# A Mamba block with an FP4 feed-forward: the out projection in three fp32r passes, sums of the second norm moved, and a new order of work

**Profile.** One profiled execution on the slowest core, in us unless ns is written; L12 is line 12 of the kernel. 1 busy time (PEld: TensorE's weight loads), 2 busy tenths in 40 slices (PEclk: granted clock), 3 DMA queues, 4 the chain that ended last, 5 costly groups with the idle time before them and its releaser, 6 DMA issues.

```text
span 577.5 us, 10630 instructions
## 1 busy us (share of the span) xinstructions
PE 526.7 (91%) x3318; PEld 468.2 (81%) x3318; DVE 504.7 (87%) x1185; ACT 349.6 (61%) x788; POOL 275.1 (48%) x373
## 2 busy tenths in 40 slices
PE   1667778999999999999999999999999999999885
PEld 1455568879988898989988898889888998899774
DVE  5889897999799988998799979999899879888873
ACT  4367657755696448755785558745865577345331
POOL 1255535634465346634564345633763426644641
PEclk9976999999999999999999999999999999999997
DMA  7120210100000100010000100010000000000000
GB/s 277 54 80 20 73 38 1 46 2 8 12 20 19 56 19 19 19 54 13 20 10 19 56 20 19 19 56 20 19 10 18 21 10 20 20 27 11 20 11 27
DMA packets 16232, 18.55 MB, mean 32 GB/s; under 512 B 1584, under 2 KB 15536, under 8 KB 15920
## 3 DMA queue, kind: packets, MB, share of 16 engines
q1 hardware_dynamic: 16176, 17.87, 9.6%
HBM read 13.67 MB, written 4.19 MB: 31 GB/s over the span
## 4 chain that ended last, share of the span: by engine, by line
PE 75%; DVE 11%; issue 7%; ACT 6%; POOL 1%; ACTq 0%; DVEq 0%; POOLq 0%
PE ffn L481 18%; PE proj L392 13%; PE ffn L503 12%; PE tr L464 8%; PE proj L406 5%; PE y L448 4%; PE tr L456 2%; PE tr L488 2%; PE tr L423 2%; DVE u L1004 2%; PE tr L432 1%; PE tr L434 1%; PE tr L470 1%; ACT hq_hi L818 1%; PE y L450 1%
## 5 line engine op out<-in xcount | busy, mean ns | idle before, releaser
L1437 POOL TENSOR_TENSOR xq_sum<-xq_sum,xq_neg 128x256 f32<-128x256 f32 x44 | 36.6, 831 | 149.4 <-DVE xq_sum L1162 84.8
L812 ACT ACTIVATE sg<-ffn 128x256 f32<-128x256 f32 (+1 forms) x96 | 34.4, 359 | 89.4 <-PE ffn L481 89.2
L1431 POOL TENSOR_TENSOR hq_nrm<-hq_src,hq_inv 128x704 f32<-128x704 f32 x34 | 50.4, 1483 | 48.2 <-DVE hq_inv L1140 48.2
L1004 DVE SCALAR_TENSOR_TENSOR u<-proj,prm,u 128x511 f32<-128x511 f32 (+2 forms) x96 | 70.5, 734 | 2.1 <-ACT u L670 1.6
L1437 POOL TENSOR_TENSOR hq_sum<-hq_sum,hq_neg 128x704 f32<-128x704 f32 x34 | 48.0, 1411 | 35.6 <-DVE hq_sum L1162 35.6
L481 PE MATMUL ffn<-wgu_hi,xq_hi 128*128 128x512 f32 (+1 forms) x192 | 62.0, 404 | 0.8 <-DVE wd_lo L1190 0.8
L464 PE MATMUL tr<-wout_t,yg 128*128 128x256 f32 x256 | 61.0, 381 | 0.0
L392 PE MATMUL proj<-xn_hi,win_hi 128*128 128x512 f32 x128 | 45.4, 437 | 13.9 <-DVE u L1004 4.9
L481 PE MATMUL ffn<-wgu_hi,xq_lo 128*128 128x512 f32 (+1 forms) x192 | 56.5, 375 | 0.0
L481 PE MATMUL ffn<-wgu_lo,xq_hi 128*128 128x512 f32 (+1 forms) x192 | 56.4, 375 | 0.0
L464 PEld LDWEIGHTS tr<-wout_t,yg 128*128 128x128 f32 x256 | 46.2, 190 | 5.0
(11 more groups left out here) (167 smaller groups left out, 1540.8 us busy)
## 6 DMA issues: line engine op xcount, KB each, us to landing
xf<-in_x SPq DMA_DIRECT2D x8, 512.0 KB, 3.7
xr<-in_x SPq DMA_DIRECT2D x32, 128.0 KB, 2.1
out<-xr SPq DMA_DIRECT2D x32, 128.0 KB, 1.7
xq_src<-in_w_gu SPq DMA_DIRECT2D x12, 128.0 KB, 2.0
cst<-in_consts SPq DMA_DIRECT2D x1, 1176.0 KB, 6.4
u<-in_w_in_t SPq DMA_DIRECT2D x1, 1024.0 KB, 8.4
hq_src<-in_w_down SPq DMA_DIRECT2D x2, 352.0 KB, 5.8
wout_t<-in_w_out_t SPq DMA_DIRECT2D x1, 512.0 KB, 9.4
```

The costliest lines, as they stand in the source:

```text
L812: act.activation(sg[:, 256 * g:256 * g + GW[g]], ffn_b[g % 2][:, 0:GW[g]], ACT.Silu).then_inc(sg_set[g].sem, 1)
L1004: dve.scalar_tensor_tensor(dst, proj_b[b][:, 0:TILE - i], param("conv_w")[:, k:k + 1], dst, ALU.mult, ALU.add).then_inc(conv[m].sem, 1)
L1431: pool.tensor_tensor(qnrm[q][:], qsrc[q][:], qinv[q][:].unsqueeze(2).broadcast_to([P, QSH[q], BLK]), ALU.mult).then_inc(q_norm[q].sem, 1)
L1437: pool.tensor_tensor(qsum[q][:], qsum[q][:], qneg[q][:].unsqueeze(2).broadcast_to([P, QSH[q], BLK]), ALU.mult).then_inc(q_done[q].sem, 1)
```

**Old kernel.**

| what | value |
|---|---|
| time, median of 3 runs | 581.49 us (579.51 to 583.28) |
| the profiled execution's own time | 579.32 us |
| its span | 577.5 us |
| TensorE matmuls (PE) busy | 526.7 us, 91% |
| VectorE (DVE) busy | 504.7 us, 87% |
| ScalarE (ACT) busy | 349.6 us, 61% |
| GpSimd (POOL) busy | 275.1 us, 48% |
| mean granted TensorE clock | 0.975 of full |
| chain that ended last | PE 75%, DVE 11%, issue 7%, ACT 6%, POOL 1% |

**Reference program.**

```python
# x = x + attn(layernorm(x)); x = x + ffn(layernorm(x))
xz = x @ W_in.T                        # 256 -> 2*512
xi, z = jnp.split(xz, 2, axis=-1)
xc = causal_conv(xi, conv_w, taps=4) + conv_b
u = silu(xc)
Bm, Cm = jnp.split(u @ W_x.T, 2, axis=-1)          # 16 states
delta = softplus(u @ W_dt.T + b_dt)
dA = exp(delta * -exp(A_log)); dB = delta * Bm
h = dA_t[:, None, :] * h + u_t[:, :, None] * dB_t[:, None, :]   # scan over the rows
y = einsum('ben,bn->be', h, c_t) + u * D
attn = (y * silu(z)) @ W_out.T                     # 512 -> 256

# fp4_linear: both operands quantised to FP4 in blocks of 16 (scale = max|.|/6), product in f32
hh = silu(fp4_linear(x, w_gate)) * fp4_linear(x, w_up)   # 256 -> 704
ffn = fp4_linear(hh, w_down)                             # 704 -> 256
```

**Change tried.**

- The out projection multiplies fp32r parts in three passes: yg_hi*wout_hi, yg_hi*wout_lo, yg_lo*wout_hi, 12 matmuls of 128x256 per chunk in place of 4 in fp32. ScalarE copies yg to yg_hi, VectorE subtracts to yg_lo. W_out is loaded into a part of gz[1] and split once by ScalarE and GpSimd.
- The second norm: the residual addition on VectorE also gives the row sum, ScalarE makes the negative mean and, by a Square activation with bias, the sum of squared deviations. VectorE's bn_stats and bn_aggr of the chunk go, and GpSimd has 3 small steps in place of 4. The sum isn't divided by 256: the factor 16 that this leaves out is put back where the quantisation scale is made (`scaled`).
- The identity matrix is loaded by itself, the other constants behind the first weights; constants that no step reads are not loaded.
- The events of the two halves of the normalised x are one event each instead of two.
- The order of steps within a slot is another on all engines, the slots of the weight pieces are given one by one, and the slot numbers are shifted by 6 (lags -16..-4 become -10..2).

```diff
-        wout_t = sb("wout_t", [P, ME, DM])
+        wout_hi = sb("wout_hi", [P, ME, DM], F32R)
+        wout_lo = sb("wout_lo", [P, ME, DM], F32R)
...
+        wout_raw = gz[1][:, 0:ME // 2, :].rearrange("p m (h n) -> p (m h) n", n=DM)
...
             sp.dma_start(prm[:], params).then_inc(params_in.sem, 16)
             sp.dma_start(xf[:], x_v[0]).then_inc(xf_in.sem, 16)
-            sp.dma_start(cst[:], consts).then_inc(consts_in.sem, 16)
+            sp.dma_start(ident, consts[:, 0:P]).then_inc(ident_in.sem, 16)
             sp.dma_start(win_raw, w_in_t).then_inc(win_in.sem, 16)
             sp.dma_start(qsrc["x"][:], w_gu_v[0]).then_inc(wx_in.sem, 16)
             sp.dma_start(qsrc["h"][:], w_down_v[0]).then_inc(wh_in.sem, 16)
+            sp.dma_start(cst[:, P:NLOAD], consts[:, P:NLOAD]).then_inc(consts_in.sem, 16)
             sp.dma_start(wbc_t[:], w_bc_t).then_inc(wproj_in.sem, 16)
-            sp.dma_start(wout_t[:], w_out_t).then_inc(wproj_in.sem, 16)
+            sp.dma_start(wout_raw, w_out_t).then_inc(wout_in.sem, 16)
...
             def chunk_out(k):
                 if k.n == 0:
-                    pe.wait_ge(*wproj_in.done(0))
-                pe.wait_ge(*yg_set.done(k.n))
-                for m in range(ME):
-                    last = pe.matmul(tr_b[1][:, 0:DM], yg[:, m, :], wout_t[:, m, :], start=m == 0, stop=m == ME - 1)
+                    pe.wait_ge(*wout_split.done(0))
+                pe.wait_ge(*yg_lo_set.done(k.n))
+                passes = [(yg_hi, wout_hi), (yg_hi, wout_lo), (yg_lo, wout_hi)]
+                for n, (v, w) in enumerate(passes):
+                    for m in range(ME):
+                        last = pe.matmul(tr_b[1][:, 0:DM], v[:, m, :], w[:, m, :], start=n == 0 and m == 0,
+                                         stop=n == len(passes) - 1 and m == ME - 1)
                 last.then_inc(o_ps.sem, 1)
...
+            def yg_high(k):
+                act.wait_ge(*yg_set.done(k.n))
+                act.activation(yg_hi[:], yg[:], ACT.Copy).then_inc(yg_hi_set.sem, 1)
...
+            def yg_low(k):
+                dve.wait_ge(*yg_hi_set.done(k.n))
+                dve.tensor_tensor(yg_lo[:], yg[:], yg_hi[:], ALU.subtract).then_inc(yg_lo_set.sem, 1)
...
+            def chunk_mean(k):
+                act.wait_ge(*x1_set.done(k.n))
+                act.activation(x1_mean[:, k.n:k.n + 1], x1_sum[:, k.n:k.n + 1], ACT.Copy, scale=-1.0 / DM).then_inc(mean_set.sem, 1)
+
+            def chunk_squares(k):
+
+                act.wait_ge(*mean_set.done(k.n))
+                if k.n:
+                    act.wait_ge(*stats[1].done(k.n - 1))
+                act.activation(squares[:], xr[k.j][:, k.c, :], ACT.Square, bias=x1_mean[:, k.n:k.n + 1],
+                               accum_out=x1_square[:, k.n:k.n + 1]).then_inc(stats[1].sem, 1)
...
             def residual(k):
                 dve.wait_ge(*o_ps.done(k.n))
                 dve.wait_ge(*xr_in[k.j][k.c].done(k.t // 2))
-                dve.tensor_tensor(xr[k.j][:, k.c, :], xr[k.j][:, k.c, :], tr_b[1][:, 0:DM], ALU.add).then_inc(x1_set.sem, 1)
-
-            def chunk_stats(k):
-                dve.wait_ge(*x1_set.done(k.n))
-                ln_stats(1, k.n, xr[k.j][:, k.c:k.c + 1, :])
+                dve.scalar_tensor_tensor(xr[k.j][:, k.c, :], tr_b[1][:, 0:DM], 1.0, xr[k.j][:, k.c, :], ALU.mult, ALU.add,
+                                         accum_out=x1_sum[:, k.n:k.n + 1]).then_inc(x1_set.sem, 1)
...
+            def chunk_scale(k):
+
+                pool.wait_ge(*stats[1].done(k.n))
+                if k.n:
+                    pool.wait_ge(*normed[1].done(k.n - 1))
+                pool.tensor_tensor(lnt[1][:, 0, :], x1_square[:, k.n:k.n + 1], ln_c[:, 3, 0:1], ALU.add).then_inc(lnfac[1].sem, 1)
+                pool.wait_ge(*lnfac[1].done(k.n, 1))
+                pool.tensor_tensor(lnt[1][:, 1, :], lnt[1][:, 0, :], ln_c[:, 1, 0:1], ALU.pow).then_inc(lnfac[1].sem, 1)
+                pool.wait_ge(*lnfac[1].done(k.n, 2))
+                pool.tensor_tensor(lnt[1][:, 3, :], x1_mean[:, k.n:k.n + 1], lnt[1][:, 1, :], ALU.mult).then_inc(lnfac[1].sem, 1)
```

More of the change, by code:

```diff
@@ L294, in build, with scaled @@
         w_taken = {"x": wx_ps, "h": wd_ps}
+        def scaled(q, n):
+            return NORM if q == "x" and n >= WX else 1.0
         def gu_place(i):
@@ L575, in step @@
-                if (k := chunk(s, -4)):
[L576 to L582, removed]
+                if (k := chunk(s, 2)):
+                    free(s, (h_mul[1], 0), (out_ready, 3))
+                    down(k)
@@ new lines, in step @@
+                if (k := chunk(s, 1)):
+                    gate(k, 1)
+                if (k := chunk(s, 1)):
+                    gate(k, 2)
+                if (t := tile(s, -6)):
+                    conv_tap(t, 2, 0)
+                if (k := chunk(s, 2)):
+                    negate("h", WH + k.n)
+                if s == -1:
+                    magnitude("x", 11)
+                if s == -2:
+                    negate("x", 9)
+                if s == -1:
+                    negate("x", 11)
@@ new lines, in step @@
+                if s == -1:
+                    gu_high(Piece(10))
+                if (k := chunk(s, -3)):
+                    copy_ut(k)
+                if s == -5:
+                    gu_high(Piece(1))
+                if (t := tile(s, -3)):
+                    weigh_u(t, 2)
+                if (t := tile(s, -3)):
+                    q0_high(t)
+                if s == -2:
+                    copy_down(Piece(0))
+                if s == -5:
+                    magnitude("x", 3)
+                if (t := tile(s, -4)):
@@ new lines, in step @@
+                if (k := chunk(s, -1)):
+                    chunk_norm(k)
+                if (t := tile(s, -5)):
+                    gate_z(t, 0, 0)
+                if s == -5:
+                    negate("x", 3)
+                if s == -4:
+                    magnitude("x", 5)
+                if (t := tile(s, -4)):
+                    repeat_d(t)
+                if (t := tile(s, -7)):
+                    keep_tail(t, 0, 0)
+                if s == -4:
+                    negate("x", 5)
@@ new lines, in step @@
+                if (k := chunk(s, -2)):
+                    chunk_squares(k)
+                if s == -3:
+                    negate("x", 8)
+                if s == -5:
+                    magnitude("x", 4)
+                if (t := tile(s, -3)):
+                    weigh_u(t, 1)
+                if s == -1:
+                    magnitude("h", 1)
+                if (t := tile(s, -4)):
+                    copy_c(t, 1)
+                if s == -4:
+                    magnitude("h", 0)
+                if s == -4:
+                    gu_high(Piece(4))
@@ new lines, in step @@
+                if (t := tile(s, -6)):
+                    keep_tail(t, 3, 1)
+                if s == -4:
+                    gu_high(Piece(5))
+                if (t := tile(s, -3)):
+                    weigh_u(t, 0)
+                if s == -1:
+                    gu_high(Piece(11))
+                if (t := tile(s, -4)):
+                    copy_db(t, 0)
+                if (k := chunk(s, 0)):
+                    gate(k, 0)
+                if s == -2:
+                    negate("x", 10)
@@ new lines, in step @@
+                if (k := chunk(s, 2)):
+                    copy_hq(k)
+                if (t := tile(s, -6)):
+                    conv_tap(t, 3, 1)
+                if (t := tile(s, -3)):
+                    weigh_u(t, 3)
+                if (k := chunk(s, -3)):
+                    state_high(k)
+                if (k := chunk(s, -1)):
+                    negate("x", WX + k.n)
+                if (k := chunk(s, -1)):
+                    magnitude("x", WX + k.n)
+                if (t := tile(s, -7)):
+                    keep_tail(t, 1, 1)
@@ L962, in _ @@
+                if s == -7:
+                    gu_high(Piece(0))
+                if (k := chunk(s, 1)):
+                    magnitude("h", WH + k.n)
+                if s == -2:
+                    gu_high(Piece(9))
+                if (t := tile(s, -4)):
+                    gate_z(t, 2, 0)
+                if s == -8:
+                    negate("x", 0)
             logs()
@@ new lines, in step @@
+                if (t := tile(s, -7)):
+                    convolve(t, 1, 1, 2)
+                if (k := chunk(s, 0)):
+                    gated(k, 1)
+                if (t := tile(s, -5)):
+                    bc_delta(t, 0)
+                if s == -5:
+                    w_scales("x", 5)
+                if s == -6:
+                    round_off("x", 2)
+                if s == -5:
+                    round_off("x", 4)
+                if s == -2:
+                    w_scales("x", 11)
@@ new lines, in step @@
+                if (t := tile(s, -8)):
+                    x_low(t, 0)
+                if (t := tile(s, -8)):
+                    x_low(t, 1)
+                if s == -3:
```

(191 more changed lines are left out.)

742 lines of the change are left out of this document (344 added, 398 removed).

**After the run.** The kernel now needs 2.6% more time.

The changed kernel takes 596.09 us (median of 4 runs, 594.36 to 599.98) against 581.55 us before (median of 4 runs): a ratio of 1.0261, 95% interval 1.0199 to 1.0322. It is slower by 2.6%, where 574 us, 1.3% faster, was forecast. The profiled execution took 596.88 us, its span is 595.1 us.

The account below looks back on a forecast made before the run. TensorE was taken to bound the kernel where the out projection runs, VectorE and waits the fill. Terms: 581.5 - 9.9 (matmuls) + 3 (waits) - 1 (fill) + 1 (tail) = about 574.5 us; predicted 574 us, range 563 to 588.

Parts of the forecast that it names:

- TensorE bounds the steady part, VectorE close behind: From 120 to 250 us, where the out projection runs, TensorE is busy 128.73 of 130 us, VectorE 119.69.
- The out projection gives back 0.31 us per chunk, 9.9 us in all: Out projection on TensorE: 1.73 us per chunk falls to 1.42; 32 chunks give 9.9 us, all on the path.
- The added steps on VectorE and ScalarE, 3.1 and 38 us: Work off TensorE: VectorE gets net 3.1 us more, ScalarE 38 us for a copy and a square, plus a small mean.
- 2 to 4 us of waits come back because VectorE has less slack: Steady part: VectorE has less slack and yg passes two engines before TensorE, so 2 to 4 us of gain return.
- 1 us won in the fill: Fill, 0 to 120 us: earlier identity and weight loads and rearranged weight pieces were put at 1 us of gain.
- The strongest way to the other side: Fuller VectorE and ScalarE: new order makes TensorE wait about 0.6 us per chunk, 19 in all, 590 us; slower: 0.15.
- The tail 1 us longer: Last chunk's tail: the extra steps make it about 1 us longer.

**Why the prediction was wrong.**

The main cause of the slowdown is the new order of the steps: it is enough by itself, and with it in place the new work changes the time by nothing that could be measured. With the old work (fp32 out projection, norm statistics on VectorE) in the new order and with the new loads, the kernel took 599.44 us, a ratio of 1.0282 (1.0237 to 1.0327) to the kernel before; the whole change has 1.0261 (1.0199 to 1.0322). The step of the prediction that failed is the price of the order: it put a gain of 1 us on it in the fill, and in the steady part only 2 to 4 us of waits, for another reason.

- **TensorE bounds the steady part, VectorE close behind: right for the kernel before.** There TensorE was busy for 128.73 of 130 us. In the changed kernel it is 124.56, and VectorE 123.45.
- **The out projection gives back 0.31 us per chunk, 9.9 us in all: right in size.** In the chain of waits it takes 1.41 to 1.50 us after the change and 1.73 us before. The time didn't follow, as the slots in which a tile's scan factors are made got longer by more: a tile of four chunks in the middle of the run took 64.6 us after and 63.2 us before.
- **The added steps on VectorE and ScalarE, 3.1 and 38 us: right in size** (0.68, 0.63 and 0.50 us each), but the prediction left out what GpSimd does to VectorE. VectorE's busy time rose by 27.1 us and not by 3.1. 20.3 us of that are three steps that now often start while a GpSimd instruction runs: its z_hi scan went from 1.19 to 1.98 us, the fp32r split of q0 from 0.87 to 1.75 us, one rounding of 128x704 from 0.88 to 1.08 us. Another 2.5 us are the read-outs of the row sums, which the prediction didn't count.
- **2 to 4 us of waits come back because VectorE has less slack: too small, and mostly not the reason.** Without VectorE's subtraction of yg_lo, 21.8 us of its work, and with the rounding unstretched by it, the kernel took 591.51 us, 4.6 us less (6.7 us by the ratios), and stayed 1.45% slower than before.
- **1 us won in the fill: the step that failed first.** The first finished chunk came 8.7 us later (its final sum began at 151.5 us and not 142.8). VectorE was busy for 84.9 of the 100 us from 20 to 120 us, and for 90.2 before. The prediction gave the reordered lists one guessed microsecond and traced no step of them. The kernel with old work and new order shows most of this delay (6.5 us). With the old loads put back and the scan factors' steps in their old places it took 595.85 us (1.0243), against 597.57 us with the new loads: most of the loss lies in the order of the compute steps, not in the loads.
- **The order in the steady part: left out of the sum.** Once per tile, TensorE's projection of z row 3 writes a PSUM bank that VectorE's mask product c_lo still reads. The new order put that product behind the z_hi scan, which a GpSimd product stretches to 2 us, and TensorE waited 8.1 us for it in eight tiles. With this one product moved ahead of the scan, the changed kernel took 591.20 us, 4.9 us less. TensorE also waited 5.8 us for ScalarE's repeat of C, which stands later in the new order. With the late scan factors alone put into the kernel before (masks and z_hi scan on VectorE, repeats of C and dB on ScalarE, transposes on TensorE), it took 589.47 us, 7.9 us more (1.0142, 1.0094 to 1.0189); there the wait for the repeat of C is 6.5 us and that for c_lo only 1.3, as the scan isn't stretched. In the changed kernel, moving the repeats back as well won nothing (592.52 us).
- **The strongest way to the other side was put at 590 us: fuller engines, and with them TensorE waits from the new order.** The side was right and the order had a part in it, but no engine has to be fuller for it.
- **The tail 1 us longer: it wasn't;** the last chunk ends as far behind as the one three before (17.5 and 17.4 us behind the kernel before).

The parts don't add up, and this stays open. The order alone costs 2.8%, the new work in the old order, at places of my choosing, 2.9% (599.74 us; 1.0220 to 1.0353), both together 2.6%. So putting back the order alone doesn't bring the time back either, and whether the new work would pay in a list made for it isn't shown. In the new order the new work gains 3.4 us by the medians (596.09 against 599.44 us) and 0.2% by the ratios, which the intervals don't set apart from nothing. Which steps cost the fill its time isn't shown by a run. The trace of the old work in the new order points at VectorE's list, where rounding steps of the weights stand ahead of the first z_lo scan (59.8 and not 52.2 us). But the scan factors' steps put back into that kernel gave 597.57 us, and VectorE's down-weight steps put one slot later in the changed kernel 603.76 us, which is worse.

**What to carry to other kernels.**

- Where each engine runs a fixed list, a change of the lists is a change of its own with a price of its own: run the old work in the new order before crediting or blaming the work. Here a few moved steps cost 1.4% with the same instructions.
- For each matmul look up which readers have to leave the PSUM bank that it writes, and where they stand in their engine's list; a wait with the releaser "issue" may be such a reader. Then look at what stretches the steps ahead of it: the same place cost 1.0 us per tile behind a stretched scan and 0.2 us behind one that wasn't.
- In a fill a delay can stay to the end: none of the kernels here made up at the last chunk what it had lost at the first finished one. Follow the new lists there step by step instead of guessing.

**What the runs showed of the hardware.**

VectorE's z_hi scan of 128x512, both inputs in SBUF, took 2.08 us when a GpSimd product of 1.28 us began just ahead of it (364.68 and 364.96 us), and 1.19 us in the kernel before, where GpSimd was idle while it ran. The excess is close to what the product had left: with 1.01 us left the scan took 2.09 us in most tiles, and with c_lo moved ahead of the scan, 0.41 us left, 1.49 us. The other way round it is GpSimd that is late: in the kernel before with the late scan factors, a scan began at 359.83 us and took 1.22 us, and a GpSimd product that began at 360.05 us took 2.09 us, where it took 1.30 us without the scan. The mask product c_q, one of whose inputs is in PSUM, ran across the start of the GpSimd product of 364.68 us and took 0.67 us, as elsewhere. The Trainium skill, page "SBUF — State Buffer", section "Who interferes with whom", says that a VectorE instruction with two SBUF inputs contends with a GpSimd instruction that reads SBUF, that the order of issue decides which of them blocks, and that one with at most one SBUF input doesn't contend outside the 2-port modes. These rows agree with it. For the z_hi scan the order decides the meeting: with the order of before, the new work left it at 1.19 us. For the 128x704 rounding it takes both: it was 0.88 us with only the new order or only the new work, and 1.08 us with the two together.

TensorE's granted clock from 20 to 120 us was 0.85 of full in the changed kernel and 0.90 before, that is, more time at the lower of its two levels (1.2 and not 2.4 GHz), in a stretch in which its waits had grown. With the old work in the new order it was 0.90 as before, and that kernel's first finished chunk was 2.2 us earlier than the changed one's; part of the difference in the fill may be this clock, which no run isolates. It isn't what makes the kernel slower as a whole: with a mean granted clock of 0.977 the changed kernel took 595.30 us, and the kernel before 579.32 us with 0.975.
